# A transformer layer with Performer attention and a mixture of experts on one core: small weights packed into one transfer, the opening and the last batch put in another order

## The chip, the cores and the metric

One core of one Trainium2 chip. The metric is the device time of one execution in microseconds (us), lower is better.

## The reference, cut to what matters

```python
# x: token ids [8, 512]; coords [32000, 64]; D = 192; 12 heads of 16; M = 44 random features
basin = coords[ids];  emb = basin @ proj_w.T
h = emb / sqrt(mean(emb**2) + 1e-8) * norm_w

xn = layernorm(h);  q, k, v = split_heads(xn @ W_qkv)
def features(t, is_query):      # dash = (t * 16**-.25) @ proj_mat.T
    stab = max(dash, -1) if is_query else max(dash)
    return 44**-.5 * (exp(dash - |t|**2 / 8 - stab) + 1e-4)   # |t|**2 / 8 is 0.5 * |t|**2 / sqrt(16)
q1, k1 = features(q, True), features(k, False)
kv = k1.T @ v;  z = 1 / (q1 @ sum(k1))
h = h + ((q1 @ kv) * z) @ W_proj + b_proj

x = layernorm(h).reshape(-1, 192)
probs = softmax(x @ router_w);  p, e = max(probs), argmax(probs)   # capacity 256 per expert
p = p where (running count of e) <= 256 else 0
h = h + p * (relu(x @ wi[e]) @ wo[e])                 # 8 experts, 192 -> 768 -> 192
```

## The kernel before

There are 4096 rows in 8 batches of 512 (`NB`), each of 4 tiles of 128 rows (`TPB`). Every engine runs a program of its own, written by hand in order; the engines meet at semaphores only, so a wait holds up all that stands behind it on its engine. `steps_of` unrolls the first and last steps of each loop, so a condition such as `b == NB - 1` changes one step alone.

**Opening.** Because the embedding is linear up to a scale by row, the kernel first folds the weights into tables that act on the 64 coordinates of a token: `quad` (for the two norms), `kd` (keys times random features), `kv` (keys and values), and `b`, whose columns `0:B_QD` (called hq here) give the residual row, the gate logits and the queries, and whose columns `B_QD:B_N` (called qd) give queries times random features. TensorE makes each table in PSUM, ScalarE copies its high part (`f_hi`) and VectorE the rest (`f_lo`), so that a product is two single-pass matmuls (`two_pass`). The weights come in by DMAs: SyncE issues the ids, `nw`, `proj_in`, `rw` and `pm` (L400 to L404), ScalarE the first columns of the constants and `wqkv` (L645, L646). All small ones count on `w_in`, and VectorE (L839 to L842) and ScalarE (L652) wait for all five. GpSimd issues one indirect DMA for each tile of rows (`gather`, L481, 32 of them); it waits for nothing but the ids, and runs 9 of them before the first `power`.

**Stage A**, one step for each batch, builds the keys' state. TensorE: `basin_t` (transposes), `embed`, `key_scores`, `key_values`, `state` (L1374). VectorE: maxima (L973), `nmax` (L976), `stats` (L867 to L875), `split_basin`. GpSimd: `power` (L489, the inverse roots of a batch's rows, without which `nmax` of its first tile can't be made), `gather` of the batch four ahead, `sum_values` and `weigh_values` (L510, L512, L517), without which `state` can't run. After the gathers of batch 3, GpSimd also clears and fills `ev` (L500 to L505), which is read in stage B only.

**Stage B**, again one step for each batch: queries, features (ScalarE's exponential L753, then GpSimd's L587 adds the constant EPS_FEAT in three pieces), `attend` (L1527), `normalise` on VectorE (L1101, L1102), transposes (L1536) that ScalarE evacuates into `at` (L712), `project` (L1548), and on VectorE `row_sums`, `row_stats`, and for the batch before `route`, `route_slot` and `gate`, which find each row's expert and slot. GpSimd makes the inverse root of the row variances (`row_tail`, L579) and scatters the rows to their slots in DRAM (`send`, L546). In ScalarE's step the order is: exponentials, then `wait dscl_r` and the gate's exponential (L763), then the evacuations of `at` (L712). `dscl` is the first thing that `route_slot` makes (L1079).

**Stage C** takes 39 tiles of 128 rows of one expert each, two tiles (a pair) for each step. Seven tiles are known early: in the last step of B, `first_table` (L1159 to L1176) makes their places from the counts of the first six batches; SyncE reads these seven values into registers, waits for the sends of those batches, and loads the rows (L435). `first_weights` and `fetch` copy the expert's `wi` into `wi_room`; `normed` (L1135) normalises rows, `rows_t` (L1624) transposes them, `hidden` (L1636, L1641) and the product with `wo` (L1666) follow. `last_places` (L1564 to L1567), after the first pair, gives VectorE the counts for the table of all other tiles; SyncE then stores eight blank tiles and loads tile 7 and on.

## Time and profile before

| | us |
|---|---|
| three runs, in order | 452.23, 458.30, 457.20 |
| their median | 457.2 |
| the profiled execution | 453.72 |
| its span, first to last instruction | 451.9 |
| its mean granted TensorE clock, share of full | 0.971 |

Times in the trace are us from the start of the span; about 1.8 us of the profiled execution lie around it. PE is TensorE's matmuls and PEld its weight loads, DVE VectorE, ACT ScalarE, POOL GpSimd; SPq and ACTq are the queues of DMA issues. An fp32 matmul of the program is two instructions in the trace. `[idle before <-releaser]` at the end of a row of the timeline is how long the engine stood idle before it, and what ended that.

### The profile page before, as it was taken

Reading aid. Unit: us, or ns where it says so; the run is one execution under the profiler, and the core shown is the slowest. Engines: PE = TensorE matmul, PEld = TensorE weight load, DVE = VectorE, ACT = ScalarE, POOL = GpSimd, SP = SyncE. Lnnn points to the kernel's source line nnn. Section 1 sums busy time; section 2 is a strip of 40 time slices with the busy share of each in tenths; the row PEclk is TensorE's granted clock in tenths of the full one; section 3 lists DMA queues with packets and bytes.
Section 4 is the critical chain, followed back from the end, with each engine's and each line's share of the span. In section 5 each row is a group of like instructions: output and inputs, shape, how many; then the busy total and the mean of one; then the engine's idle time right before and its main releaser. Section 6 shows DMA issues by size and latency. Waiting matters only on the chain.

```text
span 451.9 us, 10229 instructions
## 1 busy us (share of the span) xinstructions
PE 407.4 (90%) x3122; PEld 372.9 (83%) x3123; DVE 239.9 (53%) x813; ACT 189.5 (42%) x442; POOL 195.7 (43%) x228
## 2 busy tenths in 40 slices
PE   6976888997899999999998978999999999999970
PEld 6766776875798989898986878899999999999970
DVE  1276788887656686776776575322322332242110
ACT  3353676676545346345344143243234224324200
POOL 6368888544334547557456414121221221222130
PEclk9996999999999999999999699999999999999995
DMA  6546111000079901001001213211111111121000
GB/s 118 17 97 104 17 12 14 0 1 1 18 198 270 286 2 37 28 9 39 19 21 37 63 42 120 66 48 38 39 36 35 42 51 45 36 62 37 19 24 0
DMA packets 30568, 24.23 MB, mean 54 GB/s; under 512 B 5062, under 2 KB 28666, under 8 KB 30537
## 3 DMA queue, kind: packets, MB, share of 16 engines
q1 hardware_dynamic: 25753, 15.79, 13.2%
q0 software_dynamic: 4432, 7.55, 8.1%
q10 hardware_dynamic: 352, 0.52, 0.4%
q8 instruction: 15, 0.25, 0.2%
q14 instruction: 16, 0.13, 0.1%
HBM read 15.78 MB, written 8.74 MB: 54 GB/s over the span
## 4 chain that ended last, share of the span: by engine, by line
PE 68%; DVE 13%; POOL 8%; issue 4%; ACT 2%; DMA 1%; SPq 0%; POOLq 0%; DVEq 0%; ACTq 0%
PE psum L1666 17%; PE psum L1636 11%; PE psum L1527 7%; PE psum L1641 6%; PE psum L1548 4%; POOL basin_all L481 4%; PE psum L1337 4%; PE psum L1338 3%; PE psum L1624 2%; PE psum L1507 2%; PE psum L1374 2%; PE psum L1508 2%; PE psum L1509 2%; POOL scales L489 1%; DVE rmax L973 1%
## 5 line engine op out<-in xcount | busy, mean ns | idle before, releaser
L617 POOL DMA_INDIRECT out<-ev_flat,oidx x39 | 38.5, 987 | 127.8 <-DVE ev_flat L1275 74.6
L1666 PE MATMUL psum<-w_all,s_flat 128*128 x468 | 79.5, 327 | 1.3 <-ACT s_flat L802 1.3
L1666 PEld LDWEIGHTS psum<-w_all,s_flat 128*128 128x128 f32 x468 | 75.6, 190 | 1.8 <-issue 1.7
L802 ACT ACTIVATE s_flat<-psum 128x384 f32<-128x384 f32 x78 | 32.0, 495 | 98.7 <-PE psum L1641 98.7
L1275 DVE SCALAR_TENSOR_TENSOR ev_flat<-psum,ev_flat 128x192 f32<-128x192 f32 x39 | 16.3, 418 | 99.4 <-PE psum L1666 99.4
L1636 PE MATMUL psum<-ev_flat,wi_room 128*128 128x128 f32 x468 | 55.6, 275 | 1.4 <-ACT ev_flat L778 1.4
L1636 PEld LDWEIGHTS psum<-ev_flat,wi_room 128*128 128x128 f32 x468 | 54.7, 192 | 1.7 <-issue 1.7
L546 POOL DMA_INDIRECT slots<-row,slot x32 | 32.7, 1022 | 44.6 <-issue 37.8
L1527 PE MATMUL psum<-kv,features_sb 128*128 128x102 f32 (+1 forms) x320 | 42.0, 287 | 3.1 <-POOL features_sb L587 2.6
L1527 PEld LDWEIGHTS psum<-kv,features_sb 128*128 128x128 f32 x320 | 40.2, 202 | 4.5 <-issue 2.7
L481 POOL DMA_INDIRECT basin_all<-in_L_tok_basin_coords,idx x32 | 31.4, 980 | 11.1 <-issue 8.9
L1013 DVE TENSOR_REDUCE smax<-psum 128x6 f32<-128x264 f32 x64 | 26.3, 429 | 14.0 <-PE psum L1338 13.2
L1641 PE MATMUL psum<-ev_flat,wi_room 64*128 64x128 f32 x468 | 31.5, 281 | 0.0
L753 ACT ACTIVATE features_sb<-psum 128x512 f32<-128x512 f32 x40 | 24.0, 599 | 16.0 <-PE psum L1509 12.3
L1641 PEld LDWEIGHTS psum<-ev_flat,wi_room 64*128 64x128 f32 x468 | 27.7, 187 | 2.4
L1337 PE MATMUL psum<-f_b_hi,xt 128*128 128x264 f32 (+1 forms) x96 | 27.8, 315 | 1.7 <-DVE smax L1013 0.8
L1143 DVE COPY wi_room<-w_all 128x768 f32 x39 | 21.9, 561 | 13.1 <-issue 11.8
L1338 PE MATMUL psum<-f_b_lo,xt 128*128 128x264 f32 (+1 forms) x96 | 28.1, 303 | 0.0
L587 POOL TENSOR_SCALAR features_sb<-features_sb 128x1024 f32<-128x1024 f32 (+1 forms) x24 | 21.9, 914 | 14.0 <-ACT features_sb L753 8.6
L973 DVE TENSOR_REDUCE rmax<-psum 128x1 f32<-128x528 f32 x32 | 22.5, 702 | 4.8 <-PE psum L1338 4.8
L786 ACT ACTIVATE wi_room<-w_all 128x384 f32 x39 | 20.4, 526 | 9.9 <-issue 5.3
L1548 PE MATMUL psum<-wp,at 97*128 97x200 f32 (+1 forms) x128 | 24.1, 332 | 0.0
(260 smaller groups left out, 816.8 us busy)
## 6 DMA issues: line engine op xcount, KB each, us to landing
w_all<-in_L_ffn_wo SPq DMA_DIRECT2D x8, 576.0 KB, 8.2
ev_flat<-slots SPq DMA_DIRECT2D x39, 102.0 KB, 2.0
w_all<-in_L_ffn_wi SPq DMA_DIRECT2D x16, 192.0 KB, 3.7
w_all<-in_L_ffn_wi SPq DMA_DIRECT2D x16, 96.0 KB, 3.8
slots<-blank SPq DMA_DIRECT2D x8, 102.0 KB
slots<-blank SPq DMA_DIRECT2D x1, 714.0 KB, 6.0
out<-ev_flat,oidx POOLq DMA_INDIRECT x39, 2.3
basin_all<-in_L_tok_basin_coords,idx POOLq DMA_INDIRECT x32, 3.5
```

Of the source, the lines that this page charges most:

```text
L481: g.indirect_dma_start(out=basin_all[:, b, j, :], out_offset=None, in_=coords, in_offset=bass.IndirectOffsetOnAxis(ap=idx[:, b, j:j + 1], ...
L546: g.indirect_dma_start(out=slots, out_offset=bass.IndirectOffsetOnAxis(ap=slot[u][:, j:j + 1], axis=0), in_=row[u][:, j, :], in_offset=Non ...
L617: g.indirect_dma_start(out=out_rows, out_offset=bass.IndirectOffsetOnAxis(ap=oidx[u][:, 0:1], axis=0), in_=orow[u], in_offset=None, bounds ...
L802: a.activation(hid[u % 2][k].rearrange("p (g r) n -> p r g n", r=2)[:, r], bank(hb[k][r], DF // 2).rearrange("p (g n) -> p g n", n=P), ACT ...
L973: link(v.tensor_reduce(rmax[u][:, j:j + 1], psum[:, q:q + 2, 0:HALF], AX.XY, ALU.max))
L1337: mm(dst, lhsT=lhsT, rhs=f_hi[name][:, c0:c1], start=True, stop=False)
L1338: return mm(dst, lhsT=lhsT, rhs=f_lo[name][:, c0:c1], start=False, stop=True)
L1527: ins = mm(where, lhsT=eq[:, i, j * P:(j + 1) * P], rhs=weights, start=jj == 0 and i == 0, stop=jj == 1 and i == CH - 1, skip_group_check= ...
L1548: ins = mm(psum[:, (7, 5)[pair], jj * EXT:(jj + 1) * EXT], lhsT=at[pair][0:rows, (jj * 2 + k) * P:(jj * 2 + k + 1) * P], rhs=wp[0:rows, k, ...
L1636: mm(psum[:, hb[k][f % 2], f // 2 * P:(f // 2 + 1) * P], lhsT=wi_now[u][k][:, f * P:(f + 1) * P], rhs=xe[k][:, f % 2, :], start=f < 2, sto ...
L1641: ins = mm(psum[:, hb[k][f % 2], f // 2 * P:(f // 2 + 1) * P], lhsT=wi_now[u][k][r, DF + f // 2 * P:DF + (f // 2 + 1) * P], rhs=xe[k][r, 1 ...
L1666: ins = mm(bank(yb[k], D), lhsT=hid[u % 2][k][:, f, :], rhs=wo_all[:, bass.ds(e, 1), f, :].rearrange("p e n -> p (e n)"), start=f == 0, st ...
```

## The change

- The values of `proj_w`, `norm_w`, `router_w` and `proj_mat` are put by the host into columns of the constants. One DMA of 311 columns, issued by SyncE second, takes the place of four of SyncE's and one of ScalarE's. VectorE copies `rw` into `pw` ahead of the rest.
- VectorE's sequence for the indices has one dependent step fewer.
- TensorE's order of tables: `kd`, `kv`, hq, then the query channels, four warm-up matmuls in place of ten, the transposes and `embed` of batch 0, its first key scores, and qd last. ScalarE and VectorE follow. VectorE makes qd's rest and splits batch 1 between `rmax` and `nmax` of the first tile.
- ScalarE's copy into `ind` goes to the end of batch 0 of stage A.
- GpSimd issues two of batch 3's gathers ahead of `power(1)` and two behind it, and prepares `ev` in step 5 instead of ahead of step 0.
- In the last step of B, GpSimd's `row_tail` stands behind all three pieces of L587 instead of behind the first. VectorE copies the first experts' weights behind `first_table`, then normalises both pairs, then takes `normed(0)`, and only then `route_slot` and `gate` of batch 6. `normed(2)` goes from the first step of C to the head of the last `route_slot`.

```diff
+C_PROJ = C_FIRST
+C_NW = C_PROJ + 2 * DB
+C_RW = C_NW + 2
+C_PM = C_RW + 2 * NE
+C_PACK = C_PM + HD
...
+def packed(c, proj_w, norm_w, router_w, proj_mat):
+    a = c.copy()
+    a[0:KC, C_PROJ:C_NW] = np.asarray(proj_w, np.float32).reshape(2, KC, DB).transpose(1, 0, 2).reshape(KC, 2 * DB)
...
-                sp.dma_start(nw[:], norm_w.rearrange("(k p) -> p k", p=KC)).then_inc(w_in, 16)
-            sp.dma_start(proj_in[:], proj_w.rearrange("(k p) d -> p k d", p=KC)).then_inc(w_in, 16)
-            sp.dma_start(rw, router_w.rearrange("(k p) e -> p k e", p=KC)).then_inc(w_in, 16)
-            sp.dma_start(pm[:], proj_mat).then_inc(w_in, 16)
+            sp.dma_start(cst[:, 0:C_PACK], consts[:, 0:C_PACK]).then_inc(w_in, 16)
...
# GpSimd
             gather(2, (1, 2, 3))
-            gather(3)
-            for u in range(2):
-                g.memset(ev[u], 0.0).then_inc(mask_r, 1)
...
+            gather(3, (0, 1))
+            def eps_sums():
...
                 if has(b, 1):
                     power(b + 1)
+                if b == 0:
+                    gather(3, (2, 3))
                 if has(b, 4):
                     gather(b + 4)
+                if b == NB - 3:
+                    eps_sums()
...
-                    if n == 0 and has(b, -1):
+                    if n == (2 if isinstance(b, int) and b == NB - 1 else 0) and has(b, -1):
                         row_tail(b - 1, 1 - u)
...
# VectorE, stage A
                     link(v.tensor_reduce(rmax[u][:, j:j + 1], psum[:, q:q + 2, 0:HALF], AX.XY, ALU.max))
+                    if j == 0 and isinstance(b, int) and b == 0:
+                        dve.wait_ge(prep_hi, A_QD)
+                        for n, where in ((0, 7), (1, 4)):
...
+                        split_basin(1, 0, 1)
...
# VectorE, route_slot
+                if isinstance(b, int) and b == NB - 1:
+                    normed(2, 0, 2)
                 dve.wait_ge(std_r, b * 2 + 1)
...
# VectorE, last step of stage B
                     first_table()
-                if prior:
+                    first_weights()
+                    normalise(b, 0)
+                    normalise(b, 1)
+                    normed(0, 0, 0)
                     route_slot(b - 1, 1 - u)
-                normalise(b, 0)
-                if prior:
                     gate(b - 1, 1 - u)
-                normalise(b, 1)
+                else:
+                    if prior:
+                        route_slot(b - 1, 1 - u)
+                    normalise(b, 0)
+                    if prior:
+                        gate(b - 1, 1 - u)
+                    normalise(b, 1)
                 if has(b, 2):
                     split_x(b + 2, u)
-                if isinstance(b, int) and b == NB - 1:
-                    first_weights()
...
# TensorE, opening
+            pe.wait_ge(prep_v, V_BD)
+            pe.wait_ge(prep_hi, A_FT1)
+            random_features((2, 3), (2, 3)).then_inc(prep_pe, 1)
             for k in range(2):
                 ins = mm(psum[:, 5, 0:2 * D], lhsT=gt[:, k, :], rhs=wqkv[:, k, D:3 * D], start=k == 0, stop=k == 1)
             ins.then_inc(prep_pe, 1)
...
             by_channel(bank(1), (0, 1)).then_inc(prep_pe, 1)
-            keep_warm(2, 6)
-            pe.wait_ge(prep_v, V_QUAD)
-            pe.wait_ge(prep_hi, A_FT0)
-            random_features((0, 1), (7, 4)).then_inc(prep_pe, 1)
...
-            keep_warm(8, 6)
+            keep_warm(4, 6)
...
             key_scores(0, 0, 0)
-            tables_hq()
+            random_features((0, 1), (7, 4)).then_inc(prep_pe, 1)
...
# TensorE, last step of stage B
+                if not more:
+                    pe.wait_ge(h1_r, b * TPB)
                 attend(b, u, 0)
```

## Rows read from the trace of the kernel before

**Rows 1.** The page: busy time, share of the span, instructions.
```profile
PE 407.4 (90%) x3122; PEld 372.9 (83%) x3123; DVE 239.9 (53%) x813; ACT 189.5 (42%) x442; POOL 195.7 (43%) x228
```
**Rows 2.** Timeline, 0 to 24 us: start, us, engine, line, operation, count, idle before.
```profile
1.22 0.57 SPq L401 DMA_DIRECT2D nw<-in_L_tok_norm_w  x1
...
6.05 0.42 DVE L840 TENSOR_TENSOR pw<-proj_in,nw 96x256 f32<-96x256 f32 x1 [1.66 <-DMA pm<-in_L_attn_proj_mat]
...
12.17 2.87 PE L1323 MATMUL psum<-wqkv,gt 96*128 96x384 f32 x4
...
16.31 1.04 PE L1307 MATMUL psum<-gt,wqkv 96*96 96x128 f32 x8
...
23.15 0.69 DVE L867 TENSOR_TENSOR quad<-psum,basin_all 128x512 f32<-128x512 f32 x1 [2.60 <-PE psum L1338]
```
**Rows 3.** DMA issues, 0 to 22 us: KB, us from issue to landing.
```profile
wqkv<-in_L_attn_W_qkv ACTq DMA_DIRECT2D x1, 432.0 KB, 4.1
```
**Rows 4.** Timeline of GpSimd, 25 to 93 us.
```profile
25.19 1.68 POOL L489 TENSOR_TENSOR scales<-pow_in,neg_half 128x8 f32<-128x8 f32 x1 [9.12 <-DVE pow_in L875]
...
35.65 0.87 POOL L500 MEMSET ev_flat<- 128x425 f32 x2
...
37.85 1.68 POOL L489 TENSOR_TENSOR scales<-pow_in,neg_half 128x8 f32<-128x8 f32 x1
...
58.35 1.67 POOL L489 TENSOR_TENSOR scales<-pow_in,neg_half 128x8 f32<-128x8 f32 x1 [0.66 <-DVE pow_in L875]
...
92.18 1.01 POOL L510 TENSOR_TENSOR vsum<-val 128x384 f32<-128x384 f32 x1 [1.34 <-ACT val L698]
```
**Rows 5.** Timeline of VectorE and of TensorE, 39 to 48 us.
```profile
39.64 0.21 DVE L976 TENSOR_SCALAR nmax<-rmax,scales 128x1 f32<-128x1 f32 x1 [1.89 <-POOL scales L489]
...
47.94 0.52 PE L1374 MATMUL psum<-features_sb,vp 128*64 128x132 f32 x5 [0.81 <-POOL vp L517]
```
**Rows 6.** Timeline of the last step of stage B, 246 to 250 us.
```profile
248.05 1.75 POOL L587 TENSOR_SCALAR features_sb<-features_sb 128x1024 f32<-128x1024 f32 x2
...
246.93 0.57 DVE L1070 TENSOR_TENSOR cnt<-cnt,onehot 128x8 f32<-128x8 f32 x3
...
248.37 0.78 DVE L1163 TENSOR_TENSOR past<-cst,ends 1x56 f32<-1x56 f32 x1
...
249.24 1.30 PE L1527 MATMUL psum<-kv,features_sb 128*128 128x102 f32 x10 [2.30 <-POOL features_sb L587]
```
**Rows 7.** From the first table to the first expert: timeline, and SyncE's loads at L435.
```profile
250.69 0.15 DVE L1170 SCALAR_TENSOR_TENSOR tile_slot<-exp,within 1x7 int32<-1x7 f32 x1
...
L435 SPq DMA_DIRECT2D ev_flat<-slots x7: 332/333/483, 255.7 to 259.0; - x7
...
DMA to landing us min/median/max: 2.0/3.0/3.3
...
251.82 0.23 ACT L763 ACTIVATE pexp<-dscl 128x32 f32<-128x32 f32 x1 [4.24 <-DVE dscl L1079]
257.68 0.59 ACT L712 ACTIVATE at<-psum 96x512 f32<-96x512 f32 x1 [5.63 <-PE psum L1536]
...
258.51 2.89 PE L1548 MATMUL psum<-wp,at 96*128 96x200 f32 x16
263.94 2.92 PE L1636 MATMUL psum<-ev_flat,wi_room 128*128 128x128 f32 x24 [0.78 <-ACT ev_flat L778]
```
**Rows 8.** VectorE's timeline, 284 us.
```profile
284.90 0.38 DVE L1135 TENSOR_SCALAR ev_flat<-ev_flat 128x192 f32<-128x192 f32 x1 [2.89 <-DMA ev_flat<-slots]
```
**Rows 9.** Stretches: length, busy time (instructions) by engine, PEclk, DMA share, GB/s.
```profile
34.69:37.18 2.49, 0.00 (x1) 0.00 (x0) 1.47 (x3) 0.73 (x2) 2.31 (x5) 0.86 0.98 154
...
251.50:258.20 6.70, 6.56 (x32) 6.10 (x32) 2.96 (x14) 0.75 (x2) 2.94 (x3) 0.50 0.21 62
...
260.05:263.94 3.89, 1.98 (x12) 1.49 (x12) 3.49 (x14) 1.47 (x4) 0.00 (x0) 1.00 0.30 98
...
37.18:46.60 9.42, 8.48 (x33) 7.76 (x34) 6.61 (x18) 4.39 (x9) 7.97 (x11) 0.50 0.50 83
```

More of the change, by code:

```diff
@@ L117, in bc, with lm_tower @@
     return a.to_broadcast(shape)
[L120 removed]
+def lm_tower(nc, ids, coords, w_qkv, w_proj, b_proj, wi, wo, consts, out):
     with ExitStack() as ctx:
@@ L704, in step_a @@
                         keep_sums(b - 1)
+                    if j == 3 and isinstance(b, int) and b == 0:
+                        act.wait_ge(w_rest, 16 * 3)
+                        a.activation(ind, cst[:, C_IND:C_IND + CH * P], ACT.Copy)
             steps_of(act, NB, step_a, ahead=2, peel=2)
@@ L1229, in _ @@
             steps_of(dve, NB, step_b, ahead=2)
-            normed(0, 0, 0)
             row_sums(NB - 1, (NB - 1) % 2, 1)
@@ L1262, in step_c @@
             def step_c(p, h, u):
-                if has(p, 2, NPAIR):
+                if has(p, 2, NPAIR) and (not isinstance(p, int) or p):
                     normed(p + 2, h + (u + 2) // (ROT // 2), (u + 2) % (ROT // 2))
@@ L1324, in _ @@
             ins.then_inc(prep_pe, 1)
-            pe.wait_ge(prep_hi, A_FT1)
-            pe.wait_ge(prep_v, V_BD)
-            random_features((2, 3), (2, 3)).then_inc(prep_pe, 1)
+            for k in range(2):
+                mm(psum[:, 0, k * KC:(k + 1) * KC], lhsT=pw[:, k, 0:P], rhs=ident[0:KC, 0:KC], start=True, stop=True)
+            for k in range(2):
+                mm(psum[:, 0, D:EXT], lhsT=pw[:, k, 0:P], rhs=rc[:, k, :], start=k == 0, stop=k == 1)
+            for k in range(2):
+                ins = mm(psum[:, 0, B_Q:B_QD], lhsT=gt[:, k, :], rhs=wqkv[:, k, 0:D], start=k == 0, stop=k == 1)
+            ins.then_inc(prep_pe, 1)
             by_channel(bank(1), (0, 1)).then_inc(prep_pe, 1)
-            keep_warm(2, 6)
-            pe.wait_ge(prep_v, V_QUAD)
-            pe.wait_ge(prep_hi, A_FT0)
-            random_features((0, 1), (7, 4)).then_inc(prep_pe, 1)
             def two_pass(dst, lhsT, name, c0, c1):
@@ L1385, in flip_state @@
                 nc.tensor.transpose(PS[0:2 * LEFT, 2 * P:3 * P], s_t[:, 2 * P:], ident).then_inc(st_r, 1)
-            keep_warm(8, 6)
+            keep_warm(4, 6)
             basin_t(0, 0)
-            keep_warm(2, 0)
+            keep_warm(2, 7)
             pe.wait_ge(prep_v, V_KV)
             embed(0, 0)
-            pe.wait_ge(prep_v, V_KD)
-            def tables_hq():
-                for k in range(2):
-                    mm(psum[:, 2, k * KC:(k + 1) * KC], lhsT=pw[:, k, 0:P], rhs=ident[0:KC, 0:KC], start=True, stop=True)
-                for k in range(2):
-                    mm(psum[:, 2, D:EXT], lhsT=pw[:, k, 0:P], rhs=rc[:, k, :], start=k == 0, stop=k == 1)
-                for k in range(2):
-                    ins = mm(psum[:, 2, B_Q:B_QD], lhsT=gt[:, k, :], rhs=wqkv[:, k, 0:D], start=k == 0, stop=k == 1)
-                ins.then_inc(prep_pe, 1)
+            pe.wait_ge(prep_v, V_HQ)
+            pe.wait_ge(prep_hi, A_FT0)
             def transposed_wp():
@@ L1444, in step_a @@
                     basin_t(b + 1, 1 - u)
-                if isinstance(b, int) and b == 0:
-                    pe.wait_ge(prep_v, V_HQ)
                 key_scores(b, u, 1)
@@ L1449, in step_a @@
                     spread_max(b - 1)
+                if isinstance(b, int) and b == 0:
+                    pe.wait_ge(prep_v, V_QD)
                 key_values(b, u, 0)
@@ L1688 @@
         args.append(nc.dram_tensor(f"in_{name}", a.shape, mybir.dt.from_np(a.dtype), kind="ExternalInput").ap())
-    c = constants()
+    c = packed(constants(), inputs["L0_tok_proj_w"], inputs["L0_tok_norm_w"], inputs["L0_ffn_router_w"], inputs["L0_attn_proj_mat"])
     arrays["in_consts"] = c
```

94 lines of the change are left out of this document (47 added, 47 removed).

## The prediction

> **What bounds the kernel now.** I read the page first, then the chain of waits, then the timeline around each place that the diff touches. The page [rows 1] shows TensorE busy for 90% of the span, every other engine for 53% or less. So in stages B and C, where TensorE hardly stands still, an edit on another engine is worth nothing unless it ends a wait of TensorE. The chain of waits says where that is so. It leaves TensorE in the opening (weights, tables, the first rows), in the first half of stage A, where it runs along GpSimd, and in the last step of B with the hand-over to C. The diff works on just these three places.
>
> The opening: VectorE and ScalarE wait for the small weights until 6.05 [rows 2]. TensorE then makes one table after another and VectorE's first `stats` can begin only at 23.15 [rows 2]; `power(0)` follows at 25.19 [rows 4]. GpSimd had stood idle for 9.12 us before it. From there GpSimd is the bound: the seven gathers left of batches 2 and 3 run to 35.65, `ev` is prepared until 37.85, and only then comes `power(1)` [rows 4]. VectorE's `nmax` waited 1.89 us for it, and TensorE's `state` waited 0.81 us for GpSimd's weights of batch 0 [rows 5]. TensorE's granted clock is 0.50 from 37.18 to 46.60 [rows 9], that is 1.2 of its 2.4 GHz. As GpSimd is last in this stretch, that costs little now.
>
> The last step of B: TensorE waits 2.30 us for GpSimd's constants, to 249.24 [rows 6], and is at 1.2 GHz from 251.50 to 258.20 [rows 9], while `attend` runs. The first expert's matmuls start at 263.94 [rows 7].
>
> **The change, part by part.** The sum is made against the profiled execution, 453.72 us, of which 451.9 are its span and 1.8 lie around it.
>
> *Packed weights.* The issue moves to 1.22, the place of the old second DMA [rows 2]. It carries 311 columns of 128 rows, 156 KB. What has to land is bounded from below by a landing in 2.0 us of one of the 102 KB row loads [rows 7], from above by `wqkv`, 432 KB in the same time on the same engines, 4.1 us [rows 3]: it lands between 3.2 and 5.3. I take 3.4 us, nearer to `wqkv`, with which it must share: 4.6 in place of 6.05. VectorE then has one small copy more (0.1). Gain 1.3, bounds 0.6 and 2.7. The shorter index sequence brings the gathers 0.2 us forward, which the 9.12 us of idle time cover.
> The trace puts a small DMA of SyncE issued last, `pm`, at the end of the wait [rows 2]. The Trainium skill ("DMA: Bandwidth & Descriptors", Rules for kernel authors) wants many small transfers coalesced, and says in the same table that spreading DMAs over issuing engines doesn't raise bandwidth, as they interleave on the same 16 engines. The first rule speaks for the change, the second against a large part of it: the packed DMA now shares with `wqkv` from its first byte. By the first alone the gain would be at its upper bound, by the second at its lower; no row tells them apart.
>
> *Tables.* Four matmul instructions of 384 columns took 2.87 us at 12.17, and eight of 128 columns 1.04 at 16.31 [rows 2]. The second is 1.0 ns for a column, the first 1.9, so TensorE runs at its lower level up to about 16 us although it is busy. If the clock rises at the same moment, half of the 1.3 us is lost, as more of the tables is made at the lower level: 0.65. Taken out of the path ahead of batch 0's transposes are qd (4 times 264 columns, 1.1 at the upper level), twelve warm-up instructions of 128 columns (1.3 to 1.6) and a short wait for the query channels (0.3). Put in is hq (1.8 to 2.4). Net 0.8 gained, bounds 0 and 1.4. What is left out of warm-up could cost clock; the engine is busy with tables all the time, so I take nothing. `stats` and `power(0)` come 1.3 - 0.65 + 0.8, about 1.5 us sooner, bounds 0.3 and 3. Qd's rest and the split of batch 1 stand on VectorE between `rmax` and `nmax`, 1.5 us in the shadow of `power(0)` (1.68 us, [rows 4]).
>
> *GpSimd's order.* Up to `power(2)` it has the same gathers to issue, but not `ev`: 37.85 - 35.65 = 2.2 us less [rows 4]. `power(1)` has two gathers fewer ahead of it, so `nmax` no longer waits for it. Late next is the landing of batch 2's rows, which VectorE's split needs and the loads of expert weights delay; it moves with `power(0)`. GpSimd stays last for `state(0)`, so this takes up 1.5 + 2.2 = 3.7 us. Later in A GpSimd and VectorE take turns as last (0.66 us of idle time before `power(3)` [rows 4]), and both have moved by the same amount. In step 5 `ev` meets 1.34 us of idle time [rows 4]; it overruns by 0.9, and this delays a sum that TensorE reads some us later. I take 0, bounds 0 and 0.9. ScalarE's `ind` falls into idle time: 0. Stage A: -3.7, bounds -1.5 and -5.5. Stage B is TensorE's own and hands the gain on.
>
> *Last step of B.* The constants lose the row powers ahead of them, and `attend` begins about 1.1 us before 249.24 [rows 6]. Against that, VectorE is held by them: `past` took 0.78 us [rows 6] beside L587, where its neighbours of that size take 0.2. The second and third piece now come while VectorE builds `cnt`, whose three adds ran unhindered in 0.57 beside the row powers [rows 6]. I count two such holds there against two in the table before, and one longer: `first_table` ends 0.45 later, bounds 0 and 1.
> The Trainium skill ("GPSIMD Engine Reference", Specifications) has GpSimd's SBUF interface shared with VectorE and contended by instructions with two SBUF inputs. The trace agrees for L587, but not for the row powers, beside which those adds kept their speed. By the rule, the powers would hold the table too where they now stand, up to 1 us more.
> Then comes what I think decides. SyncE reads the first table, done at 250.84, and issues the first rows at 255.7, the second 0.5 later; they land in 2.0 to 3.3 [rows 7]. I take 258.8 for the second, 259.25 with the hold. VectorE now does `normed(0)` (0.35) before `route_slot`. But ScalarE's program is unchanged, and its copies into `at` stand behind the wait for `dscl`, the first product of `route_slot`. Before, `dscl` was there at 251.8 and ScalarE copied at 257.68 [rows 7]. Now the chain is: rows landed 259.25, `normed` 0.35, `dscl` 0.2, exponential 0.3, `at` 0.6, both `project` 2.75, transposes 0.65, their evacuation with its latency 0.75: the first expert starts at 264.85, against 263.94 [rows 7]. So +0.9, bounds 0 and 2, and the weights copied sooner (they were not last) bring nothing. `send` and `row_tail` of GpSimd come later too, behind the new `gate`; the last places wait for TensorE until after that, so 0.
> `normed(2)` leaves TensorE 0.9 us earlier in C, but tile 7 waits 2.89 us for its rows, landing at 284.90 [rows 8], and SyncE's stores ahead of it hang on the last places: it is given back, 0.
>
> *The clock.* TensorE is now idle from the transposes at about 256.2 to 260.6. Idle 2.30 us before 249.24 it was at 1.2 GHz two us later [rows 6, 9]; over 260.05 to 263.94, half idle, it kept 2.4 [rows 9]. I think a low stretch likely again, but now it lies under `project` and the first expert. A stretch of 6.7 us costs 3.35 at most, and part of it falls on idle time: +2.1, bounds 0 and 4.7 (half of the 9.42 us stretch, [rows 9]).
>
> Sum: -3.7 + 0.9 + 2.1 = -0.7, so 453.0 for the profiled execution. That execution is 3.5 under the median of the runs, 457.2, and these scatter by 6; the mean of all four times is 455.4. Between these two, at 456.2, I set the time before; less 0.7 it gives 455.5, the forecast: no measurable change (2%, 9 us, is about what a measurement of this kernel can tell from none).
>
> **Rivals.**
> 1. *No low stretch at the hand-over.* Then the sum is -3.7 + 0.9 = -2.8: 453.4. For it: 260.05 to 263.94. Against: the idle stretch 34.69 to 37.18, in which the granted clock already fell, and the 2.30 us of the last step [rows 6, 9].
> 2. *Slower: a long low stretch.* As long as that in stage A, 9.42 us, and wholly under `project`, the first and second pair: +4.7, the total -3.7 + 0.9 + 4.7 = +1.9, 458.1. It turns the sign from a stretch of 5.6 us under work. For it: the idle time is longer than both of before.
> 3. *The packed transfer lands no sooner*, since it shares with `wqkv`: of the 1.5 us only the 0.8 of the tables is left. Total 0.0: 456.2.
> 4. *ScalarE's wait isn't last*, as the rows land at once or `dscl` comes sooner than I read: `project` then starts near 255.5 and the first expert at about 260.9, three us sooner: -3.7 - 3.0 = -6.7, 449.5. Against: ScalarE's order in the code.
>
> **How the numbers follow.** Forecast 0.48 (its own range 452.5 to 458.5), rival 1 0.22, rival 2 0.13, rival 3 0.09, rival 4 0.08. The range goes from 450.0 (between rival 4 and the lowest run less the gain of rival 1) to 459.8 (the highest run, 458.3, with most of rival 2). Faster by over 2% means under 448.1, which only rival 4 with the full bound of stage A reaches: 0.05. Slower by over 2% needs rival 2 and no gain in A: 0.04. Within 2%: 0.91.
>
> **What would show it.** Right: L840's successor begins near 4.7, `power(0)` near 23.7, `power(1)` right behind the fifth gather near 31.7, `state(0)` near 44.2. In the last step ScalarE's L763 ends an idle time of some 9 us, and TensorE idles over 3 us before `project`, with a granted clock of 0.50 soon after. Wrong: `at` copied before the first rows are in, a first expert more than 5 us sooner, or GpSimd no longer on the chain from 25 to 58 us.

## The result, and the profile after

| | before | after |
|---|---|---|
| median of the runs | 455.86 us (8 runs, 450.99 to 459.59) | 460.56 us (8 runs, 459.04 to 463.33) |
| profiled execution, its span | 453.72, 451.9 | 459.33, 457.5 |
| mean granted clock | 0.971 | 0.945 |

The change makes the kernel slower: the ratio is 1.0129, 95% interval 1.0093 to 1.0165, less than the 2% that the forecast names as measurable, but clear of no change. The forecast was 455.5, its range ended at 459.8. A ratio, here and below, compares only the runs up to 1.5% above the fastest of their kernel, which leaves out three of the eight before; the means of all runs differ by 4.8 us.

The page of the kernel after, to be held against [rows 1]; TensorE is busy 4.2 us longer in a span 5.6 us longer, with twelve matmuls fewer, so most of the loss is not waiting but matmuls at the lower clock:
```profile
PE 411.6 (90%) x3110; PEld 376.9 (82%) x3111; DVE 242.0 (53%) x814; ACT 189.8 (41%) x442; POOL 195.7 (43%) x228
```
Stretches of the kernel after, with the columns of [rows 9] (the last three are granted clock, DMA share, GB/s):
```profile
35.00:45.00 10.00, 9.52 (x38) 8.52 (x40) 8.20 (x20) 5.41 (x13) 8.30 (x9) 0.51 0.83 68
55.50:59.00 3.50, 3.50 (x30) 3.07 (x29) 3.03 (x10) 2.09 (x5) 1.80 (x2) 0.51 0.02 5
79.50:83.00 3.50, 3.50 (x32) 3.23 (x32) 1.76 (x6) 0.79 (x1) 1.66 (x1) 0.51 0.00 0
257.00:267.00 10.00, 7.13 (x24) 6.50 (x25) 4.01 (x19) 2.13 (x5) 3.19 (x4) 0.50 0.35 95
277.50:281.00 3.50, 3.50 (x20) 3.50 (x19) 2.58 (x11) 1.04 (x2) 2.59 (x4) 0.52 0.48 154
```
Before, two such stretches stood here, at 37 and 251 us [rows 9]. The one at 251 lay under `attend`. Now `attend` runs at full clock, and the low stretch stands at 257 and is 10 us long: it lies under the transposes, TensorE's idle time and `project`, and ends before the first expert. The three short ones are new, two of them in stage A. A fourth, not in the list, is new too: over 25 to 29 us the granted clock is 0.59.

**The first row powers came sooner, as forecast.** GpSimd's timeline, against [rows 4]:
```profile
22.76 1.68 POOL L501 TENSOR_TENSOR scales<-pow_in,neg_half 128x8 f32<-128x8 f32 x1 [5.50 <-DVE pow_in L895]
...
31.68 1.68 POOL L501 TENSOR_TENSOR scales<-pow_in,neg_half 128x8 f32<-128x8 f32 x1 [0.91 <-DVE pow_in L895]
```
`power(0)` 2.4 us sooner, `power(1)` 6.2, and the first `gmin` (L957, before L942; a minimum that VectorE takes once per batch, which I use as the mark of each batch's keys) at 36.2 instead of 39.8.

**Then it was lost.** The eighth `gmin` is at 111.9, before at 109.4. From the first to the eighth took 75.7 us, before 69.7. Timeline of batch 2, kernel after:
```profile
50.37 0.94 POOL L493 DMA_INDIRECT basin_all<-in_L_tok_basin_coords,idx  x1 [0.30 <-issue]
...
50.83 1.60 DVE L965 SCALAR_TENSOR_TENSOR farg<-kq,dmax 128x48 f32<-128x48 f32 x1
...
51.34 1.02 POOL L525 TENSOR_TENSOR vsum<-val 128x384 f32<-128x384 f32 x1
...
52.35 0.69 DVE L987 TENSOR_REDUCE rmax<-psum 128x1 f32<-128x528 f32 x1
...
54.48 0.39 PE L1368 MATMUL psum<-f_kd_hi,bt 128*128 128x264 f32 x1 [0.84 <-ACT features_sb L704]
...
56.30 3.33 PE L1405 MATMUL psum<-ek,vp 128*64 128x132 f32 x32
```
The same place before:
```profile
53.51 0.95 POOL L481 DMA_INDIRECT basin_all<-in_L_tok_basin_coords,idx  x1 [0.30 <-issue]
...
53.57 0.21 DVE L950 SCALAR_TENSOR_TENSOR farg<-kq,dmax 128x48 f32<-128x48 f32 x1
...
54.48 1.01 POOL L510 TENSOR_TENSOR vsum<-val 128x384 f32<-128x384 f32 x1
...
57.84 2.02 PE L1374 MATMUL psum<-ek,vp 128*64 128x132 f32 x32 [0.43 <-POOL vp L517]
```
`farg` is VectorE's argument of a batch's rescaling factor, `vsum` GpSimd's sum of values. `farg` takes 0.21 us by itself. After the change it takes 1.60: GpSimd's sum starts 0.5 us behind its start, and `farg` ends with that sum. `rmax`, ScalarE's exponential and TensorE's `key_scores` come behind it, TensorE idles, and the `state` matmuls then run at 1.2 GHz, 3.33 us instead of 2.02. It happens again at 63.15 (1.64 us). Such a lengthened `farg` is called held below.

**The last batch.** Kernel after, against [rows 7]:
```profile
257.70 3.50 SPq L447 DMA_DIRECT2D ev_flat<-slots  x7
259.95 0.88 DVE L1159 TENSOR_SCALAR ev_flat<-ev_flat 128x192 f32<-128x192 f32 x2 [2.27 <-DMA ev_flat<-slots]
260.75 0.18 DVE L1103 TENSOR_TENSOR dscl<-dlog,row 128x32 f32<-128x32 f32 x1
260.85 0.18 DVE L1106 TENSOR_TENSOR pos<-cnt,psum 128x32 f32<-128x32 f32 x1
260.97 0.23 ACT L782 ACTIVATE pexp<-dscl 128x32 f32<-128x32 f32 x1 [11.62 <-DVE dscl L1103]
261.10 1.06 ACT L731 ACTIVATE at<-psum 96x512 f32<-96x512 f32 x2
...
261.73 5.67 PE L1571 MATMUL psum<-wp,at 96*128 96x200 f32 x16 [2.87 <-ACT at L731]
...
268.61 2.92 PE L1661 MATMUL psum<-ev_flat,wi_room 128*128 128x128 f32 x24 [0.78 <-ACT ev_flat L797]
...
274.57 0.23 ACT L815 ACTIVATE pexp<-dscl 128x32 f32<-128x32 f32 x1 [4.82 <-DVE dscl L1103]
...
276.18 0.62 ACT L797 ACTIVATE ev_flat<-psum 128x512 f32<-128x512 f32 x1
...
277.06 1.25 PE L1661 MATMUL psum<-ev_flat,wi_room 128*128 128x128 f32 x6 [2.61 <-ACT ev_flat L797]
```
The first half is the chain of the forecast: rows landed, `normed(0)`, `dscl`, exponential, `at`, `project`. From the first table's slot row (end 252.9) to the first expert are 15.7 us; before 13.1. The second half was not in it: ScalarE's second exponential also waits for `dscl`, now behind `normed(2)`, and ScalarE's copy for the second expert stands behind that. The second expert starts 8.5 us behind the first, before 6.5.

### The profile page after: what moved, and what is told of

Its sections match the earlier page's. It is cut to its first block, busy times and chain, and to the rows that moved or that the text cites. A ratio compares the mean times of both kernels' runs of the same rounds, so it can differ in the third digit from the quotient of the medians.

```text
span 457.5 us, 10201 instructions
## 1 busy us (share of the span) xinstructions
PE 411.6 (90%) x3110; PEld 376.9 (82%) x3111; DVE 242.0 (53%) x814; ACT 189.8 (41%) x442; POOL 195.7 (43%) x228
## 4 chain that ended last, share of the span: by engine, by line
PE 70%; DVE 13%; issue 4%; DMA 3%; POOL 3%; ACT 2%; SPq 1%; DVEq 0%; POOLq 0%; ACTq 0%
PE psum L1691 17%; PE psum L1661 12%; PE psum L1666 7%; PE psum L1550 5%; PE psum L1571 5%; PE psum L1368 5%; PE psum L1369 4%; PE psum L1405 3%; PE psum L1649 2%; PE psum L1530 2%; PE psum L1532 2%; PE psum L1531 2%; DVE rmax L987 2%; DMA basin_all<-in_L_tok_basin_coords,idx 2%; DVE cnt L1092 1%
## 5 line engine op out<-in xcount | busy, mean ns | idle before, releaser
L1661 PE MATMUL psum<-ev_flat,wi_room 128*128 128x128 f32 x468 | 57.3, 280 | 3.4 <-ACT ev_flat L797 3.4
L1661 PEld LDWEIGHTS psum<-ev_flat,wi_room 128*128 128x128 f32 x468 | 56.4, 197 | 3.7 <-issue 3.7
L1550 PE MATMUL psum<-kv,features_sb 128*128 128x102 f32 (+1 forms) x320 | 39.5, 276 | 2.0 <-POOL features_sb L606 1.4
L1550 PEld LDWEIGHTS psum<-kv,features_sb 128*128 128x128 f32 x320 | 37.8, 192 | 3.4 <-POOL features_sb L606 1.7
L1571 PE MATMUL psum<-wp,at 97*128 97x200 f32 (+1 forms) x128 | 26.8, 359 | 2.9 <-ACT at L731 2.9
L1369 PE MATMUL psum<-f_b_lo,xt 128*128 128x264 f32 (+1 forms) x96 | 28.1, 303 | 0.0
L1571 PEld LDWEIGHTS psum<-wp,at 97*128 97x128 f32 (+1 forms) x128 | 23.7, 208 | 3.3 <-ACT at L731 3.3
```

The source lines that it names most:

```text
L1369: return mm(dst, lhsT=lhsT, rhs=f_lo[name][:, c0:c1], start=False, stop=True)
L1550: ins = mm(where, lhsT=eq[:, i, j * P:(j + 1) * P], rhs=weights, start=jj == 0 and i == 0, stop=jj == 1 and i == CH - 1, skip_group_check= ...
L1571: ins = mm(psum[:, (7, 5)[pair], jj * EXT:(jj + 1) * EXT], lhsT=at[pair][0:rows, (jj * 2 + k) * P:(jj * 2 + k + 1) * P], rhs=wp[0:rows, k, ...
L1661: mm(psum[:, hb[k][f % 2], f // 2 * P:(f // 2 + 1) * P], lhsT=wi_now[u][k][:, f * P:(f + 1) * P], rhs=xe[k][:, f % 2, :], start=f < 2, sto ...
```

## The experiments

Eighteen kernels, each beside runs of the kernel before on the same chip. The ratio is made as above; the last column is the plain difference of the means of all runs, whose 95% interval, from the spread of both, reaches 0.9 to 1.7 us to each side, 1.9 to 2.4 for e3, e8, e12 and the change itself.

| run | what | median (runs) | ratio | means |
|---|---|---|---|---|
| after | the change | 460.56 (8) | 1.0129 [1.0093, 1.0165] | +4.8 |
| e1 | opening only | 455.88 (12) | 1.0003 [0.9970, 1.0036] | +1.3 |
| e2 | last batch only | 458.62 (7) | 1.0103 [1.0062, 1.0144] | +4.6 |
| e3 | after, both `dscl` first | 460.15 (12) | 1.0019 [0.9976, 1.0062] | +4.5 |
| e4 | after, last `dscl` first | 459.38 (12) | 1.0073 [1.0032, 1.0113] | +4.1 |
| e5 | packed transfer only | 456.14 (12) | 1.0024 [0.9987, 1.0060] | +1.1 |
| e6 | GpSimd's order only | 454.86 (12) | 1.0009 [0.9986, 1.0032] | +0.2 |
| e7 | tables only | 454.34 (12) | 1.0007 [0.9978, 1.0036] | +0.3 |
| e8 | after, sum behind `farg` | 458.33 (6) | 1.0102 [1.0058, 1.0147] | +3.7 |
| e9 | e2, rows behind slots | 454.41 (12) | 0.9987 [0.9959, 1.0014] | -0.4 |
| e10 | third rows only | 456.75 (12) | 1.0028 [0.9997, 1.0060] | +1.5 |
| e11 | VectorE's order only | 456.63 (12) | 1.0022 [0.9993, 1.0051] | +1.3 |
| e12 | row powers only | 451.23 (6) | 0.9893 [0.9853, 0.9933] | -2.9 |
| e13 | e1, sum behind `farg` | 454.17 (12) | 0.9991 [0.9953, 1.0030] | -0.6 |
| e14 | e12, sum behind `farg` | 454.70 (12) | 0.9983 [0.9950, 1.0015] | -0.6 |
| e15 | opening, row powers, sum behind `farg` | 451.84 (9) | 0.9914 [0.9879, 0.9949] | -3.4 |
| e16 | after, rows behind slots | 455.85 (12) | 0.9987 [0.9948, 1.0026] | +0.1 |
| e17 | e12 again | 452.97 (12) | 0.9973 [0.9942, 1.0004] | -2.0 |
| e18 | opening, row powers | 453.72 (12) | 0.9971 [0.9932, 1.0009] | -1.9 |

### e1, e2: which half

e1 is the kernel after with the last batch's lines as before, e2 the kernel before with those lines changed.

> The changed kernel with the last step of stage B and the first of C as before. My theory: of the 5.6 us that the changed kernel's profiled span is longer, 2.4 come from stage A (more stretches at 1.2 GHz, and VectorE held by GpSimd's sums) and 3.2 from the end of stage B and the head of C. So this one stands near +2.4 us of before (0 to +4), and power(0) comes at about 22.8. Rival (all of the loss is the end of stage B): at or under the time before, up to 3 us faster.

> The kernel before with only the new order of the last step of B and head of C. My theory: ScalarE's two waits for dscl cost 3 us or more, so +3 to +5 us against before, with an idle time of ScalarE over 9 us before its exponential in step 7. Rival (the end costs only when it begins at another phase of the clock): within 1 us of before.

Measured +1.3 and +4.6, together 5.9 where the whole costs 4.8, within the errors. The last batch is the loss; the opening is no gain, and its +1.3 is itself within its error of 1.5. In e1's profile `power(0)` is at 27.9, not 23. TensorE's timeline in the opening, e1:
```profile
19.44 1.91 PE L1329 MATMUL psum<-gt,wqkv 96*96 96x128 f32 x8
```
and the kernel after, the same eight matmuls:
```profile
16.45 1.04 PE L1335 MATMUL psum<-gt,wqkv 96*96 96x128 f32 x8
```
In e1 TensorE is still at the lower rate after 21 us, with the same opening in its program. The first row powers of the profiles tell how often (e5 to e7, which have parts of the opening, left aside): with the changed opening 22.7, 22.8, 23.7, 26.0, 26.0, 27.3, 27.6, 27.9, 27.9 (nine, mean 25.8), with the old one 25.2, 25.3, 25.3, 25.6, 25.6, 25.6, 25.7, 26.5 (eight, mean 25.6). In the three early ones of the nine the eight matmuls take 1.04 us, in the other six 1.91 or 1.92. With the old opening they too take 1.78 to 1.92 in four of the eight (e9, e10, e11, e14), but there TensorE is at the upper rate by 19.3 us at the latest: the four matmuls for `qd` that follow take 1.13 us, where four of the same size before them took 1.97, and `power(0)` loses no more than 1.3 us.

### e3, e4: the waits for `dscl`

```
 first_weights(); normalise(b, 0 and 1)
+row_scale(b - 1, 1 - u)          # dscl alone, out of route_slot; e3 only
 normed(0, 0, 0)
 ...
-normed(2, 0, 2)
 dscl of the last batch
+normed(2, 0, 2)                  # e3 and e4
```

> The changed kernel, but dscl of batch 6 is made ahead of normalise and normed(0), and dscl of batch 7 ahead of normed(2). My theory: ScalarE's two waits go, the first expert starts 4 to 6 us sooner and the second pair 2 us sooner still: 6 to 9 us faster than the changed kernel, so 2 to 4 faster than before. Rival (the loss there is the clock, which falls anyway while TensorE idles): 0 to 2 us faster than the changed kernel.

> The changed kernel with dscl of batch 7 ahead of normed(2), that of batch 6 left behind normed(0). My theory: only the second wait goes, 1.5 to 3.5 us faster than the changed kernel, and the first expert starts as late as in it. Rival (the second wait is hidden, since the second pair waits for the last table): 0.

Measured +4.5 and +4.1: a miss for the theory that `dscl` was all. For e3 the two columns of the table disagree, though, as its twelve runs spread over 11 us: four lie at 453.3 to 456.4, where no run of the change lies, six at 460.8 to 464.3, and the profiled one took 462.98. So the size of e3's effect is open. Its profile serves here to show what `project` waited for. Timeline of e3's last batch:
```profile
263.03 0.59 ACT L731 ACTIVATE at<-psum 96x512 f32<-96x512 f32 x1 [2.13 <-PE psum L1565]
264.01 0.59 ACT L731 ACTIVATE at<-psum 96x512 f32<-96x512 f32 x1 [0.39 <-PE psum L1565]
...
265.07 0.38 DVE L1164 TENSOR_SCALAR ev_flat<-ev_flat 128x192 f32<-128x192 f32 x1 [0.39 <-DMA ev_flat<-slots]
...
265.36 0.18 DVE L1111 TENSOR_TENSOR pos<-cnt,psum 128x32 f32<-128x32 f32 x1
...
265.69 4.41 PE L1577 MATMUL psum<-wp,at 96*128 96x200 f32 x16 [1.71 <-DVE pos L1111]
```
ScalarE's copies no longer wait. But `project` of pair 0 has a second wait, `pref_used`: its bank holds the prefix that VectorE's `pos` reads. `pos` stood behind the landing of the rows as well, so the wait was taken over by its neighbour. The first expert came 14.2 us behind the first table, after 15.7, so 1.5 us were won where 4 to 6 had been expected. Most of what that execution is longer than the kernel after comes earlier: its eighth `gmin` is at 116.2, 4.3 us later. In e4 the second expert came 6.9 us behind the first, after 8.5: that term is real, and small beside the first.

### e5, e6, e7: the parts of the opening

> The kernel before with the small weights packed into one transfer and the id arithmetic of the change, nothing else. Theory: the first product starts some 0.3 us sooner (5.7 instead of 6.05), the first row powers at 25 us as before within 0.7, the stretch from the second to the eighth gmin 69.6 us as before: 454 to 455.5, no difference. Rival (the ids land later beside the wider transfer, 5.07 instead of 3.4, the gathers are late and the opening shifts against GpSimd's sums): row powers 0.5 to 1.5 later, 456 to 458.

> The kernel before with GpSimd's order alone changed: half of the gather of batch 3 and the mask sums moved behind. Theory A (the gain of the opening is real, and it is the hold of VectorE beside the sums that eats it, which depends on where the sums fall): second row powers at 33 to 35 us instead of 37.9, second gmin 1.5 to 2.5 sooner; then either no argument is held, and the time is 452.5 to 453.5, or one or two are held at 1.6 us with low clock at the states, and the time is 455 to 458. Rival (the loss sits in the moved tables, and GpSimd's order is a pure gain): 452 to 453.5, no held argument.

> The kernel before with the order of the tables alone changed (kd ahead of kv, the random features of the query and ten warm-up matmuls fewer, ind late). Theory (the clock of the opening: fewer warm-up matmuls leave it at 0.50 longer): first row powers between 24 and 28 us from run to run, second gmin 0 to 3 us later, time 455 to 457.5. Rival (order is a gain of 0.8 to 1.5, GpSimd's order sets the second row powers at 38 us anyway): second gmin as before at 51.8, time 454 to 455.

(What e5 and e8 call the stretch from the second to the eighth `gmin` is that from the first; and e7 has six warm-up matmuls fewer, not ten.) The parts are e1's lines taken apart: the packed transfer and the id arithmetic; GpSimd's `gather(3)` split and `eps_sums` late; the order of tables, warm-up and `ind`. None differs from no change. With the packed transfer alone `pw` starts at 5.9 instead of 6.05. With GpSimd's order alone `power(1)` is at 34.4 instead of 37.9 and the first `gmin` at 37.6, but the second, expected some 2 us sooner, at 53.0 and the eighth at 111.0; one argument is held, for 0.62 us. With the tables alone `power(0)` is at 28.1 and the second `gmin` at 56.7, later than either theory had it, though the time is as before.

### e8: is it the hold?

```
 pool.wait_ge(kv_r, b * TPB + TPB)
+pool.wait_ge(farg_r, b + 1)
 g.tensor_tensor(vsum2, ...)
```

> The kernel after, with one wait more: GpSimd starts its sum of the values of a batch (1.02 + 0.59 us) only when VectorE's factor argument of that batch is done. Theory A (the argument, 0.21 us by itself and 1.60 and 1.64 us in the kernel after, is held beside GpSimd's sum; the TensorE gap behind it brings the clock to 0.50 for the state matmuls, 3.33 us instead of 2.02): all eight arguments 0.2 to 0.3 us, the state matmuls of batches 1 and 2 at 2.0 us, the stretch from the second to the eighth gmin some 70 to 71 us instead of 75.7, the time 455 to 456.5. Rival B (the low clock comes by itself, from the shape of the changed opening, the hold is a small part): arguments at 0.2 us, but low stretches at 55 and 79 us stay and the stretch is 72 to 74 us, the time 457.5 to 459. Rival C (the hold goes, but the later sum makes the values and the state as late as before): stretch 75 to 76 us, time 460.

From the first to the eighth `gmin` 75.7 after, 69.7 before, 70.9 here, all arguments at 0.21, the `state` matmuls at full speed:
```profile
51.08 0.21 DVE L966 SCALAR_TENSOR_TENSOR farg<-kq,dmax 128x48 f32<-128x48 f32 x1
...
51.43 1.02 POOL L526 TENSOR_TENSOR vsum<-val 128x384 f32<-128x384 f32 x1 [0.39 <-DVE farg L966]
...
54.84 2.02 PE L1406 MATMUL psum<-ek,vp 128*64 128x132 f32 x32
```
The low stretches at 55 and 79 us are gone (one at 65.8 is there instead), and the profiled execution takes 455.51. Theory A holds for this profile, which is the quickest of e8's six executions. The runs, 458.3, miss its number and lie where rival B had them. Nor is the hold all of the difference in the stretch: it is 75.7 to 76.7 in the four profiles with held arguments, 73.0 and 72.9 in the two with the changed opening and none (e1, e18), 69.8 to 70.9 in the three with the wait (e8, e13, e15), and 69.7 to 72.3 in the seven with the old opening, whose code up to there is the same. So some 3 us go with the hold; the rest is not explained. In the twenty profiles arguments of 1.6 us stand only in kernels with the changed opening and without this wait: after, e3 and e4 (two each) and e16 (one). Two of these kernels started late (`power(0)` 26.0 in e3, 27.3 in e16), so an early start is not needed. Each of the seven started 0.51 to 0.61 us ahead of GpSimd's sum. At 0.66 us (e5) and 0.91 us (before) `farg` isn't held.

### e9 to e12: the parts of the last batch

e9 is e2 with two calls moved; e10 to e12 each are the kernel before with one part of e2 (third rows; VectorE's order; row powers with TensorE's wait for `h1_r`).

```
-normed(0, 0, 0)                  # e9, against e2
 route_slot(b - 1, 1 - u); gate(b - 1, 1 - u)
+normed(0, 0, 0)
 ...
-normed(2, 0, 2)
 dscl of the last batch
+normed(2, 0, 2)
```

> The kernel before with the changes to the last batch alone, but VectorE normalises the first expert's rows only behind the slots and gate of batch 6, and the third rows only behind the scaling of batch 7's logits. Theory A (ScalarE's at copies wait for dscl L1103 and TensorE's projection waits for pos L1106, and both stood behind the landing of the first rows; that pair is the whole loss of the last batch): from the first table's slot row to the first expert's hidden matmul 12 to 14 us (before 13.1, tail alone 15.4), from there to the second 6.5 (tail alone 8.4), the time as before or up to 1 us shorter, 453.5 to 455. Rival B (the normalisation of the first rows is itself needed no sooner, but the weights fetched ahead of normalise, 1.1 us of register loads and two copies of 0.56 us, delay the projection as well): 14 to 15 us, the time 455.5 to 457. Rival C (the low clock in the last batch sets it): the stretch goes with the length of the low clock, whatever the order, 15 us or more where it is 10.2 us.

> The kernel before with the normalisation of the third rows alone moved ahead of the scaling of batch 7's logits. Theory: the second exponential of ScalarE (L763) starts 3 to 5 us after the one row powers are done instead of at once, since it stands behind the landing of rows and the end of the first expert's transposes; hidden of the second expert 8 to 8.5 us behind the first instead of 6.5, then 0.5 to 1 us given back by the third: 455.5 to 456.5. Rival (the second expert is bound by its rows anyway): 6.5 us, 454 to 454.5.

> The kernel before with VectorE's order in the last batch alone changed (weights and the two normalisations first, then the first expert's rows, then slots and gate of batch 6). Theory A (the projection stands behind the landing of the first rows): first hidden matmul 15 to 16 us behind the first table's slot row instead of 13.1, the at copies in one piece at about 261 us, the time 456 to 457.5. Rival (it needs the row powers behind the constants too): 13 us, 454 to 455.

> The kernel before with GpSimd's row powers of batch 6 moved behind the constants of batch 7, and TensorE's wait for the rows of batch 7 that goes with the change. Theory: a gain of 0 to 1.2 us at the second normalisation, because the attention matmuls no longer wait 1.0 us for the constants, and nothing lost, since the logits' scaling has 3 us of room: 453.5 to 454.5. Rival (dscl is late by the powers and the projection with it): 455 to 456.

e9 against e2: -0.4 against +4.6. Two calls moved by a few lines are worth 5 us. What the rest of e2 costs is not cleared up: e9 is still some 2 us above the row powers alone (-2.9 and -2.0, e12 and e17). e9's timeline:
```profile
258.83 0.18 DVE L1084 TENSOR_TENSOR pos<-cnt,psum 128x32 f32<-128x32 f32 x1
...
259.08 1.06 ACT L712 ACTIVATE at<-psum 96x512 f32<-96x512 f32 x2
259.71 2.99 PE L1554 MATMUL psum<-wp,at 96*128 96x200 f32 x16 [0.20 <-ACT at L712]
...
263.91 2.36 PE L1644 MATMUL psum<-ev_flat,wi_room 128*128 128x128 f32 x19 [0.78 <-ACT ev_flat L778]
```
9.9 us from the first table to the first expert, less than any theory had, where the whole change has 15.7, and `project` at full clock. e10: ScalarE's second exponential waits for `dscl`, which waits for the third rows, which wait for TensorE:
```profile
273.67 0.67 DVE L1137 TENSOR_SCALAR ev_flat<-ev_flat 128x192 f32<-128x192 f32 x2 [2.80 <-PE psum L1626]
...
274.26 0.19 DVE L1081 TENSOR_TENSOR dscl<-dlog,row 128x32 f32<-128x32 f32 x1
...
274.48 0.23 ACT L796 ACTIVATE pexp<-dscl 128x32 f32<-128x32 f32 x1 [6.32 <-DVE dscl L1081]
...
276.97 3.31 PE L1638 MATMUL psum<-ev_flat,wi_room 128*128 128x128 f32 x14 [2.61 <-ACT ev_flat L778]
```
The second expert is 9.9 us behind the first (6.5 before; a low stretch of the clock is in it too), and the mean +1.5, just clear of its error, so it isn't given back. e11: +1.3 as theory A had it, but 13.0 us to the first expert instead of its 15 to 16. e12 is a gain, and larger than expected. Its TensorE:
```profile
252.31 1.30 PE L1527 MATMUL psum<-kv,features_sb 128*128 128x102 f32 x10 [1.28 <-POOL features_sb L587]
...
253.86 3.54 PE L1527 MATMUL psum<-kv,features_sb 128*128 128x102 f32 x30
...
257.68 0.64 PE L1536 MATMUL psum<-cst,attn 128*96 128x128 f32 x4 [0.28 <-DVE attn L1102]
```
The wait for the constants is 1.28 us instead of 2.30 [rows 6], and the clock does not fall behind it: thirty `attend` matmuls take 3.54 us; before they took 6.00, at 1.2 GHz. One us less of waiting brings two and a half more. The other profiles bear this out with one exception: where TensorE waited 2.28 to 2.44 us (eight profiles) the thirty took 5.17 to 6.57 us; where it waited 1.27 to 1.30 (twelve) they took 3.54 in eleven, and 6.04 in e3. The kernel after is one of the eleven.

### e13 to e18: what of the change is worth keeping

The parts of the last batch don't add up (-2.9, +1.3, +1.5 against +4.6). The traces of e11 and e2 show one reason. `project`, first in e11, then in e2:
```profile
261.84 2.99 PE L1552 MATMUL psum<-wp,at 96*128 96x200 f32 x16 [0.99 <-ACT at L712]
...
261.64 5.13 PE L1554 MATMUL psum<-wp,at 96*128 96x200 f32 x16 [3.52 <-ACT at L712]
```
ScalarE's copies come equally late in both (261.2 and 261.0), behind the landing of the rows. But in e11, without the later row powers, `attend` runs at 1.2 GHz (6.06 us) and fills the time; TensorE stands still for 0.99 us only, and `project` runs at full clock. In e2 `attend` takes 3.54 us, TensorE stands still for 3.52, and `project` runs mostly at 1.2 GHz. What the row powers win is lost in this wait. As the six runs of e12 were few, e17 is the same kernel again.

> The opening of the change, the last batch as before, and GpSimd's sum behind the factor argument. Theory A (the opening is worth its 2 to 3 us once no argument is held): gmin from first to eighth 69 to 71 us, mean 453 to 454, 1 to 2 us under the kernel before. Rival B (the clock in the opening varies with its lighter warm-up and eats the gain): first row powers anywhere from 22.8 to 28 us, mean 454.5 to 456, spread over 6 us.

> The kernel before with the row powers of batch 6 behind the constants (452.2 mean, alone) and GpSimd's sum behind the factor argument. Theory A (the wait helps only where an argument is held, and none is held in the kernel before): 451.5 to 452.7, as without the wait. Rival B (the wait is a gain of 1 to 2 us for every opening, since it keeps VectorE and GpSimd apart in each batch): 450 to 451.2.

> The opening of the change, GpSimd's sum behind the factor argument, and of the last batch's changes the row powers alone. If the parts add up (row powers -2.9, opening +1.3, wait -2.4): mean 450.5 to 452, the best of all. Rival (the opening's gain and the row powers' gain both go through the clock, and which stretches are low is drawn anew): 452 to 455.

> The kernel after with the first expert's rows normalised behind the slots and gate of batch 6, and the third rows behind the scaling of batch 7's logits. Theory A (the rows ahead of the slots are the loss of the last batch, the rest of the last batch is worth nothing either way): hidden matmul 10 to 11 us behind the first table's slot row (15.7 in the kernel after), mean 455.5 to 456.5, that is the opening alone. Rival B (with the changed opening the clock in the last batch is low for 10.2 us whatever the order): 13 to 14 us, mean 457 to 458.5.

> The same kernel as e12, run again. Theory A (the row powers are worth 2 to 3 us: the attention matmuls wait 1.28 us for the constants instead of 2.30 and run at full clock, 3.54 instead of 6.00): mean 1.5 to 3 under the kernel before. Rival B (the six runs of e12 were draws from the low end): mean 0 to 1.5 under it, as e14.

> The opening of the change and the row powers of batch 6 behind the constants, without GpSimd's wait. Theory A (the wait matters on the changed opening only, where arguments are held): mean 1 to 2 over e15, so 1.5 to 2.5 us under the kernel before, and one or two arguments of 1.6 us where the opening starts early. Rival (the wait is worth nothing in the mean): as e15, 3 us or more under the kernel before.

e16 settles the last batch: the kernel after, with the same two calls moved as in e9, stands at +0.1 instead of +4.8, 10.8 us from the first table to the first expert. e4, with only `normed(2)` moved, stood at +4.1, so `normed(0)` is the call that costs. Row powers: -2.9 and -2.0, pooled over 18 runs -2.3; by the ratio e17 alone is not clear of no change. GpSimd's wait: on the changed opening -1.1 (e8), -1.9 (e13 against e1) and -1.5 (e15 against e18), three times the same sign though each within its error (the kernels compared ran on different chips, and each figure is a difference of two differences from the kernel before); on the old opening +1.4 (e14 against e17), which neither theory of e14 had and which may be chance. The changed opening without the wait is worth +1.3 (e1) and +0.1 (e18 against e17); with it -0.6 (e13) and -2.8 (e15 against e14). The profiles have the same signs in stage A, and larger sizes: eighth `gmin` at 111.1 with the old opening (mean of seven), 114.1 with the changed one (six), 109.5 with the changed one and the wait (three). e15, the opening with the wait and the row powers alone of the last batch, is under both kernels: 451.84 us, ratio to before 0.9914, interval 0.9879 to 0.9949. Against the row powers alone (e17) its lead of some 1.4 us is within the error.

## Why the prediction was wrong, step by step

- *Packed weights*: the transfer was forecast to land at 4.6. It landed at 5.4 (ScalarE's wait for it ends at 5.43), and `pw` started at 5.7 instead of 6.05, as VectorE still had the ids to turn into indices: these landed at 5.10, before at 3.55. So the gain is 0.3 where 1.3 (0.6 to 2.7) was forecast, and the gathers began 1.4 us later, not 0.2 sooner, which GpSimd's idle time covered. The rule of the Trainium skill that speaks against it ("DMA: Bandwidth & Descriptors", Rules for kernel authors: issuing from several engines doesn't add bandwidth, the transfers interleave on the same engines) was the better guide, and the trace agrees: the 156 KB took 4.2 us to land beside `wqkv`, whose 432 KB took 4.1. Rival 3 priced just this.
- *Tables and clock of the opening*: the profile after has `power(0)` 2.4 sooner, but that was one draw. Over nine profiles the changed opening is 0.2 later, not 1.5 sooner. The step that failed is "What is left out of warm-up could cost clock; ... I take nothing", and before it the assumption that the clock rises at one moment. It rises late in six of the nine profiles with the changed opening and in e7, which has its table order alone. That the warm-up matmuls left out are the reason is argued, not shown: no run put them back, and the rise moves with the old opening as well, by less.
- *GpSimd's order, stage A*: this is the larger failure. Forecast -3.7 (-1.5 to -5.5), "this takes up 1.5 + 2.2". The profile shows 3.6 us at the first `gmin` as forecast, and +2.5 at the eighth. "Both have moved by the same amount" was wrong: VectorE and GpSimd moved against each other, and GpSimd's sum now fell on `farg`. The runs put the whole opening at +1.3. Of the 6.0 us that the profile lost between the two marks, some 3 go with the hold (e8's section); the rest, draws of the clock among it, stays open. The hold beside a GpSimd instruction stood in the prediction for the last batch; it wasn't asked of stage A.
- *First expert*: the chain through `dscl` was right in its order. From the end of the first table, forecast for 251.3 (250.84 and the hold of 0.45), it was to take 13.6 us without the clock (264.85). It took 15.7, of which `project` at 1.2 GHz is 5.67 instead of 2.89; without that the chain took 12.9. The clock term, +2.1 from a low stretch under `project` and the first expert, was too small: 2.8 under `project` alone, nothing under the first expert, and 1.6 under the second (4.54 us for its first 24 matmuls, before 2.92), from a second stretch that was not in the forecast. What was missed is `pref_used`, a second wait of `project` behind the same landing; it changed nothing in the sum, but it takes over when `dscl` alone is repaired, as the profile of e3 shows.
- *`normed(2)`*: "it is given back, 0" failed: +1.5 alone (e10). I looked at who needs the rows and not at what stands behind VectorE's wait: `dscl` of the last batch, then ScalarE's exponential, then its copy for the second expert.
- *The sum*: -3.7 + 0.9 + 2.1 = -0.7 was forecast; measured are +1.3 for the opening and +4.6 for the last batch, 5.9 against 4.8 for the whole. The last batch was +3.0 in the forecast, so 1.6 of the error is there, and 5.0 in the opening. Rival 2, slower by a long low stretch, came nearest; it too counted the opening's 3.7.
- The row powers were credited with `attend` 1.1 us sooner and nothing for the clock. They are worth some 2.3 by themselves. The change spent that and more, in the wait before `project`.

## What to carry to other kernels

Before moving an instruction that waits for a transfer ahead of others on its engine, list everything behind it, and for each consumer all of its waits: here the slots and gate of one batch fed ScalarE's copies, TensorE's bank and the last exponential, and putting `normed(0)`, under 1 us of work behind a transfer, ahead of them cost 4 us (e16 against e4), and 5 together with `normed(2)` (e9 against e2). An opening that gains 3.6 us at the first mark, as here, can have lost them by the eighth; mark one instruction per batch and follow it in both traces. And one profile of an opening is one draw: compare its marks over several.

## What the runs showed that I had not expected

- TensorE's rate in the opening changes from one execution to the next with the same program: the eight matmuls of 128 columns took 1.91 us in e1 and 1.04 in the kernel after, while the granted-clock column reads 1.00 over 15 to 25 us in both. There the duration of a known instruction tells the rate, not the column.
- A VectorE instruction of 0.21 us took 1.60 to 1.71 when it started 0.51 to 0.61 us ahead of GpSimd's two-input sum, and 0.21 at 0.66 and 0.91 us, or with the sum held 0.35 us behind its start by a wait (e8). So, by the recorded starts, an instruction can be held by one that starts after it. The Trainium skill ("GPSIMD Engine Reference", Specifications) says that GpSimd's interface to SBUF is shared with VectorE, with contention for VectorE's instructions with two SBUF inputs. `farg` is one, and the hold fits this; but VectorE's adds of `cnt`, which have two inputs too, ran unhindered beside the row powers [rows 6], and no run shows that the interface is the cause. Why an instruction already begun by the record is held, the trace doesn't tell.
- With a wait that is 1.0 us shorter (1.28 instead of 2.30) the clock stayed at 2.4 GHz under the thirty matmuls behind it, 3.54 us instead of 6.00, in eleven profiles of twelve.
